# Mixing the last four tiles of a hybrid attention and feed-forward kernel in a (token, stream) row layout

## The edit

For the last four tiles x is loaded so that a partition holds a (token, stream) pair: 128 partitions are 32 tokens with their four streams of 1024 elements, and four such groups (k) make a tile. One block-diagonal 128x128 f32 matrix, with a 4x4 block for each token, then gives all four output streams of 32 tokens in one product of 1024 columns: two instructions for a group, 32 for the four tiles. The coefficients lie with one token on a partition; four products with a 0/1 matrix (`spread`) copy them to the four partitions of each token, and VectorE picks those of the partition's own stream with a mask (`quad`) and a sum. VectorE builds the block-diagonal matrices from a 0/1 matrix and the coefficients. The stream sum is done with matrices of the same kind (`gather` times a scale), in the same number of products as before. GpSimd builds `spread` and `gather`. The branch output, times its four post coefficients, is written by ScalarE to `zs`, stored to DRAM and read back in the new layout; VectorE adds it to the product and the bias in one instruction for each group, 16 in all. The output leaves in 16 stores of 512 KB in place of 8 of 1 MB.

```diff
-    tin = [at("tin0", [128, D], F32, 6 * KB), at("tin1", [128, D], F32, 22 * KB),
-           xbuf[:, 0, :], xbuf[:, 1, :]]
-    tout = [at("tout0", [128, D], F32, 38 * KB), at("tout1", [128, D], F32, 54 * KB),
-            xbuf[:, 2, :], tin[0]]
-    ysb = at("ysb", [128, 4, 1024], F32, 70 * KB)
-    dpre = at("dpre", [128, 16, 128], F32, 191.75 * KB)
-    dmix = at("dmix", [128, 2, 8, 128], F32, 199.75 * KB)
+    xr = [at("xr0", [128, 4, 1024], F32, 6 * KB), at("xr1", [128, 4, 1024], F32, 22 * KB),
+          at("xr2", [128, 4, 1024], F32, 125 * KB), at("xr3", [128, 4, 1024], F32, 141 * KB)]
+    zs = [at("zs0", [128, D], F32, 38 * KB), at("zs1", [128, D], F32, 54 * KB)]
+    zr = [at("zr0", [128, 4, 1024], F32, 87 * KB), at("zr1", [128, 4, 1024], F32, 157 * KB),
+          at("zr2", [128, 4, 1024], F32, 70 * KB), at("zr3", [128, 4, 1024], F32, 38 * KB)]
+    spread = at("spread", [128, 4, 128], F32, 191.75 * KB)
+    gather = at("gather", [128, 4, 128], BF16, 193.75 * KB)
+    wmix = at("wmix", [128, 4, 4, 32, 4], F32, 194.75 * KB)
+    wpre = at("wpre", [128, 2, 4, 128], F32, 202.75 * KB)
+    selp = at("selp", [128, 4, 4, 4], F32, 103 * KB)
+    apre = at("apre", [128, 4, 4], F32, 103 * KB + 256)
+    cft = at("cft", [128, 4, 5, 4], F32, 103 * KB + 512)
+    selc = at("selc", [128, 4, 20, 4], F32, 104 * KB)
+    coef = at("coef", [128, 4, 4, 5], F32, 106 * KB)
+    quad = at("quad", [128, 4], F32, 6112)
...
+        z_rows = z_d.rearrange("t (i c) -> (t i) c", c=1024)
+        y_rows = y.rearrange("t (i c) -> (t i) c", c=1024)
         for u in range(4):
-            for k in range(2):
-
-                sp.wait_ge(s_tm, 10 * u + 8 + 2 * k)
-                sp.dma_start(y[128 * (4 + u):128 * (5 + u), 2048 * k:2048 * (k + 1)],
-                             tout[u][:, 2048 * k:2048 * (k + 1)]).then_inc(d_to, 16)
+            sp.wait_ge(s_yc, u + 1)
+            sp.dma_start(z_d[128 * u:128 * (u + 1), :], zs[u % 2][:]).then_inc(d_zs[u % 2], 16)
+            sp.wait_ge(d_zs[u % 2], 16 * (u // 2 + 1))
+            if u == 1:
+                sp.wait_ge(d_xo[out_slot(11)], 16 * stores_of_slot(11))
+            sp.dma_start(zr[u][:], z_rows[512 * u:512 * (u + 1), :]
+                         .rearrange("(s m) c -> m s c", m=128)).then_inc(d_zr[u], 16)
+        for u in range(4):
+            for k in range(4):
+                sp.wait_ge(s_tm, 4 * u + k + 1)
+                row = 512 * (4 + u) + 128 * k
+                sp.dma_start(y_rows[row:row + 128, :], zr[u][:, k, :]).then_inc(d_to, 16)
         for k in range(3):
             sp.wait_ge(d_xo[k], 16 * sum(1 for u in range(12) if out_slot(u) == k))
-        sp.wait_ge(d_to, 16 * 8)
+        sp.wait_ge(d_to, 16 * 16)
...
+        g.wait_ge(s_mm, NEV)
+        g.memset(spread[:], 1.0)
+        g.memset(gather[:], 1.0).then_inc(s_qd, 1)
+        g.wait_ge(s_qd, 1)
+        g.affine_select(out=spread[:], in_=spread[:], compare_op=ALU.is_ge, fill=0.0,
+                        base=0, pattern=[[128, 4], [1, 128]], channel_multiplier=-4)
+        g.affine_select(out=gather[:], in_=gather[:], compare_op=ALU.is_ge, fill=0.0,
+                        base=0, pattern=[[128, 4], [-4, 128]], channel_multiplier=1
+                        ).then_inc(s_qd, 1)
+        g.wait_ge(s_qd, 2)
+        g.affine_select(out=spread[:], in_=spread[:], compare_op=ALU.is_ge, fill=0.0,
+                        base=3, pattern=[[-128, 4], [-1, 128]], channel_multiplier=4)
+        g.affine_select(out=gather[:], in_=gather[:], compare_op=ALU.is_ge, fill=0.0,
+                        base=3, pattern=[[-128, 4], [4, 128]], channel_multiplier=-1
+                        ).then_inc(s_sp, 1)
+        x_rows = x3_d.rearrange("t (j c) -> (t j) c", c=1024)
         for u in range(4):
             g.wait_ge(d_xst[u], 16 * 16)
             g.wait_ge(d_xst[u + 4], 16 * 16)
@@ -690,7 +736,8 @@
                 g.wait_ge(d_xo[out_slot(10)], 16 * stores_of_slot(10))
             if u == 3:
                 g.wait_ge(d_xo[out_slot(9)], 16 * stores_of_slot(9))
-            g.dma_start(tin[u][:, :], x3_d[128 * (4 + u):128 * (5 + u), :]).then_inc(d_ti[u], 16)
+            g.dma_start(xr[u][:], x_rows[512 * (4 + u):512 * (5 + u), :]
+                        .rearrange("(s m) c -> m s c", m=128)).then_inc(d_ti[u], 16)
...
+        def spread_pre():
+            pe.wait_ge(s_sp, 1)
+            pe.wait_ge(s_hp, 1)
+            pe.wait_ge(s_lx, 4)
+            for k in range(4):
+                ins = pe.matmul(psR[:, k, 0:32], spread[:, k, :],
+                                hpp[:].rearrange("p a k n -> p (a k n)"),
+                                start=True, stop=True)
+            ins.then_inc(s_rd, 1)
+
+        def spread_coef():
+            pe.wait_ge(s_hc, 4)
+            pe.wait_ge(s_ac, 1)
+            for k in range(4):
+                ins = pe.matmul(psR[:, k, :], spread[:, k, :],
+                                cft[:].rearrange("p a k n -> p (a k n)"),
+                                start=True, stop=True)
+            ins.then_inc(s_rd, 1)
+
         def stream_sum(u):
 
             if u == 0:
@@ -909,32 +975,31 @@
                 pe.wait_ge(s_xh, 12 + u - 1)
             pe.wait_ge(s_pd, u + 1)
             pe.wait_ge(d_ti[u], 16)
-            for n in range(4):
+            for half in range(2):
+                for k in range(4):
+                    ins = pe.matmul(psD[u % 2][:, 512 * half:512 * (half + 1)],
+                                    wpre[:, u % 2, k, :],
+                                    xr[u][:, k, 512 * half:512 * (half + 1)],
+                                    start=(k == 0), stop=(k == 3))
+            ins.then_inc(s_px, 1)
+
+        def mix_streams(u):
+            pe.wait_ge(s_wm, u + 1)
+            for k in range(4):
+                n = 4 * u + k
+                if n == 0:
+                    pe.wait_ge(s_xh, 16)
+                if n == 2:
+                    pe.wait_ge(s_xe, 16)
+                if n == 3:
+                    pe.wait_ge(s_yc, 4)
+                if n >= 4:
+                    pe.wait_ge(s_tm, n - 3)
                 for half in range(2):
-                    c0 = 1024 * n + 512 * half
-                    ins = pe.matmul(psD[u % 2][:, 512 * half:512 * (half + 1)],
-                                    dpre[:, 4 * u + n, :], tin[u][:, c0:c0 + 512],
-                                    start=(n == 0), stop=(n == 3))
-            ins.then_inc(s_px, 1)
-
-        def mix_streams(u):
-
-            if u == 0:
-                pe.wait_ge(s_xh, 16)
-            if u == 1:
-                pe.wait_ge(s_yc, 4)
-                pe.wait_ge(s_lx, 4)
-                pe.wait_ge(s_xe, 16)
-            if u >= 2:
-                pe.wait_ge(s_tm, 10 * (u - 1))
-            pe.wait_ge(s_md, u + 1)
-            for k in range(2):
-                for n in range(4):
-                    for half in range(2):
-                        c0 = 1024 * n + 512 * half
-                        ins = pe.matmul(psD[2 * (u % 2) + k][:, 512 * half:512 * (half + 1)],
-                                        dmix[:, u % 2, 4 * k + n, :], tin[u][:, c0:c0 + 512],
-                                        start=(n == 0), stop=(n == 3))
+                    ins = pe.matmul(psD[n % 4][:, 512 * half:512 * (half + 1)],
+                                    wmix[:, u, k].rearrange("p t i -> p (t i)"),
+                                    xr[u][:, k, 512 * half:512 * (half + 1)],
+                                    start=True, stop=True)
                 ins.then_inc(s_tp, 1)
 
         def branch(t16):
@@ -976,12 +1041,14 @@
                 yield stream_t_due(t16) + 2.0
                 branch(t16)
             yield START[4] + 30.0
+            spread_pre()
             stream_sum(0)
             for u in range(4):
                 if u < 3:
                     stream_sum(u + 1)
                 stream_transposes(12 + u)
                 branch(12 + u)
+            spread_coef()
...
         def last_tiles():
-            act.wait_ge(s_hp, 1)
-            act.wait_ge(s_mm, NEV)
-            for u in range(4):
-                for n in range(4):
-                    ins = act.activation(dpre[:, 4 * u + n, :], ident[:], AF.Identity,
-                                         scale=hpp[:, u, 0, n:n + 1])
+            act.wait_ge(s_ac, 1)
+
+            def weights(u):
+                if u >= 2:
+                    act.wait_ge(s_px, u - 1)
+                for k in range(4):
+                    ins = act.activation(wpre[:, u % 2, k, :], gather[:, k, :], AF.Identity,
+                                         scale=apre[:, k, u:u + 1])
                 ins.then_inc(s_pd, 1)
+
+            act.wait_ge(s_sp, 1)
+            weights(0)
+            weights(1)
             for u in range(4):
                 act.wait_ge(s_px, u + 1)
                 act.wait_ge(s_tx, 12 + u)
                 act.activation(xp_bf[:], psD[u % 2][:], AF.Identity, bias=mb4[:, u:u + 1],
```

(142 more changed lines are left out.)

## The program it belongs to

```python
def ffn(x, W_res, W_pre, W_post, H_res_base, H_pre_base, H_post_base, gate, W_branch):
    ...
    H_res = sinkhorn_log(H_res_logits)          # 50 iterations, 4x4 per token
    H_pre = softmax(H_pre_logits)
    H_post = softmax(H_post_logits)
    g = sigmoid(gate)[0]
    H_res = (1.0 - g) * I + g * H_res
    x_streams = x.reshape(B, T, 4, 1024)
    x_pre = einsum('btnc,btn->btc', x_streams, H_pre)
    y = x_pre @ W_branch
    x_mixed = einsum('btij,btjc->btic', H_res, x_streams)
    y_distributed = einsum('btc,btn->btnc', y, H_post)
    return (x_mixed + y_distributed).reshape(B, T, 4096)

x = x + attention(layernorm(x))
x = x + ffn(layernorm(x))
x = x + (layernorm(x) @ weight.T + bias)
x = x + ffn(layernorm(x))
```

## The kernel as it stood

| | us |
|---|---|
| median of 3 runs | 2361.76 |
| lowest, highest | 2358.61, 2387.13 |
| the profiled execution | 2356.66 |
| its span on the slowest core (core 2) | 2354.8 |
| spans of the 8 cores | 2344.2 to 2354.8 |
| PE busy in the span | 2162.5 (92%) |
| DVE busy | 1582.8 (67%) |
| ACT busy | 1168.9 (50%) |
| the last eviction's product ends, about | 2195 |
| coefficients of the last four tiles ready | 2289.8 |

### Profiler output for the unedited kernel

One profiled execution on the slowest core, in us unless ns is written; L12 is line 12 of the kernel. 1 busy time (PEld: TensorE's weight loads), 2 busy tenths in 40 slices (PEclk: granted clock), 3 DMA queues, 4 the chain that ended last, 5 costly groups with the idle time before them and its releaser, 6 DMA issues.

```text
span 2354.8 us, 49018 instructions; the slowest of 8 cores (2344.2 to 2354.8 us)
## 1 busy us (share of the span) xinstructions
PE 2162.5 (92%) x18039; PEld 1311.4 (56%) x18320; DVE 1582.8 (67%) x3072; ACT 1168.9 (50%) x1604; POOL 134.8 (6%) x235
## 2 busy tenths in 40 slices
PE   4889899999998999998899999999999999999749
PEld 3778655666776777776554444454444444444313
DVE  5888545567777777777311038986788848874587
ACT  4889633455666566666432221575235542433323
POOL 0000111111111111100000000000000000000000
PEclk8999999999999999999999999999999999999879
DMA  9999699999999999999667687797867877597403
GB/s 259 312 296 300 130 126 114 119 122 121 120 121 117 121 121 122 121 109 109 203 208 214 216 257 234 214 299 247 279 204 236 282 246 254 177 311 247 161 1 143
DMA packets 172457, 447.00 MB, mean 190 GB/s; under 512 B 11360, under 2 KB 11520, under 8 KB 158976
## 3 DMA queue, kind: packets, MB, share of 16 engines
q0 software_dynamic: 56800, 164.85, 44.9%
q1 hardware_dynamic: 115424, 279.00, 37.8%
HBM read 482.80 MB, written 136.32 MB: 263 GB/s over the span
## 4 chain that ended last, share of the span: by engine, by line
PE 69%; DVE 13%; DMA 7%; issue 5%; ACT 5%; SPq 0%; DVEq 0%; ACTq 0%; POOLq 0%
PE psm L850 30%; PE psq L748 17%; PE pss L773 7%; PE pv L789 7%; DVE bn L1348 3%; PE psD L935 2%; DMA xt<-xk 2%; DVE probs L1399 2%; PE psy L950 2%; ACT ln_bf L1035 1%; DMA wsl<-wo_bf_d 1%; PE psF L874 1%; DMA wkv_bf<-wkv 1%; ACT q_bf L1061 1%; DVE Tb L1539 1%
## 5 line engine op out<-in xcount | busy, mean ns | idle before, releaser
L850 PE MATMUL psm<-wsl,actT 128*128 128x512 bf16 x3984 | 912.2, 381 | 14.6 <-DMA wsl<-wo_bf_d 4.7
L1399 DVE TENSOR_TENSOR probs<-pss,mask 128x1024 f32<-128x1024 f32 (+6 forms) x585 | 534.3, 938 | 190.5 <-PE pss L773 166.6
L850 PEld LDWEIGHTS psm<-wsl,actT 128*128 128x128 bf16 x4096 | 389.0, 98 | 456.9 <-issue 25.5
L1083 ACT ACTIVATE probsT<-probs 128x1024 bf16<-128x1024 f32 (+1 forms) x436 | 454.6, 1046 | 370.6 <-DVE probs L1399 363.6
L748 PE MATMUL psq<-lnT_own,wq_bf 128*128 128x512 bf16 x1883 | 474.8, 381 | 14.7 <-DMA wq_bf<-wq 3.1
L789 PEld LDWEIGHTS pv<-vt,probsT 128*128 128x128 bf16 x3446 | 228.6, 98 | 109.1 <-issue 24.4
L789 PE MATMUL pv<-vt,probsT 128*128 128x129 bf16 x3446 | 269.8, 221 | 18.4 <-ACT probsT L1083 7.4
L1412 DVE TENSOR_TENSOR xs<-psm,xs 128x512 f32<-128x512 f32 x128 | 87.4, 686 | 293.9 <-PE psm L850 195.9
L1099 ACT ACTIVATE xb<-xs,nm 128x512 bf16<-128x512 f32 x128 | 92.1, 720 | 377.5 <-DVE xs L1412 377.2
L773 PE MATMUL pss<-q_bf,kfm 128*128 128x128 bf16 x3446 | 265.3, 220 | 14.5 <-ACT q_bf L1061 7.7
L748 PEld LDWEIGHTS psq<-lnT_own,wq_bf 128*128 128x128 bf16 x2048 | 184.6, 98 | 159.9 <-issue 10.4
(11 more groups left out here) (167 smaller groups left out, 1752.8 us busy)
## 6 DMA issues: line engine op xcount, KB each, us to landing
wsl<-wo_bf_d SPq DMA_DIRECT2D x64, 1024.0 KB, 7.9
wsl<-wbt_bf_d SPq DMA_DIRECT2D x64, 1024.0 KB, 8.2
xt<-xk SPq DMA_DIRECT2D x48, 1024.0 KB, 8.9
wq_bf<-wq POOLq DMA_DIRECT2D x128, 256.0 KB, 11.0
wo_bf_d<-wo POOLq DMA_DIRECT2D x32, 1024.0 KB, 14.8
wbt_bf_d<-wbt POOLq DMA_DIRECT2D x32, 1024.0 KB, 16.8
x_d<-xs SPq DMA_DIRECT2D x128, 256.0 KB, 8.9
xbuf<-x_d POOLq DMA_DIRECT2D x14, 2048.0 KB, 12.4
```

Source lines behind the costliest of these rows:

```text
L850: ins = pe.matmul(psm[t][:], actT[st % 2][:, f, 128 * t:128 * (t + 1)], wsl[k % 4][:, ff, :], start=(f == 0), stop=(f == NF - 1 and st < 2))
L1083: act.activation(probsT[:, n % 3, 0:w], probs[:, n % 2, 0:w], AF.Exp, scale=SLOPES[h]).then_inc(s_ex, 1)
L1399: ins = v.tensor_tensor(probs[:, n % 2, 128 * pos:128 * (pos + cnt)], pss[n % 2][:, 128 * pos:128 * (pos + cnt)], mask[:, 128 * b:128 * (b ...
```

## Forecast, written ahead of the run

VectorE's 16 additions were taken as the limit: 2289.8 + 0.8 + 6.1 + 20.5 = 2317.2 us, plus 2 and 3 for stores, span end 2322, 33 us earlier; from about 2361 that gives 2328 us, range 2319 to 2340.

## On the chip

The edit saved 1.2% of the run time.

The kernel after takes 2331.39 us (median of 4 runs, 2329.77 the lowest), the kernel before 2360.19 beside it; the ratio is 0.9881, with a 95% interval of 0.9842 to 0.9919: 1.2% faster. One execution of the kernel after, in which all cores of one die were granted a lower TensorE clock (2661.9 us), is left out of the ratio.

The account below looks back on a forecast made before the run.

Parts of the forecast that it names:

- the number of products: Mixing of the last four tiles on TensorE: products fall from 128 to 32, at 0.43 us each 14 us.
- a slow start: First mixing products: about 2 us more because TensorE starts slow after its idle stretch (29.4 against 27.6 for the first 64).
- The limit that was named: Mixing of the last four tiles: VectorE becomes the limit, 16 additions of 128x1024 at 1.28 us, 20.5 us.
- 5 us behind the last addition: Stores at the span's end: 8.4 MB leave at 409 GB/s; 2 us of backlog and 3 for the last half megabyte.
- The lead: Ahead of the additions: spreading products 2.4 us, selection and sum 1.1, weight builds 2.6; 6.1, plus 0.8 in the Sinkhorn chain.
- The way of the branch output through DRAM: Last tile: ready near 2277 us, wanted by VectorE at 2312; store and load of 2 MB at 12.6 us each hide between.
- GpSimd's masks: Strongest way to slower: masks cost 12 us for each of six steps, hold the Sinkhorn chain some 57 us: 2385.
- More than 2%: Whole kernel: faster by over 2% would need 47 us; chance 0.03.

## Review

### Why the prediction was right on the time and wrong on the limit

**The main cause.** The mixing of the last four tiles is bounded by TensorE's f32 products before and after the change, and the change halves them: the unbroken piece of products shrinks from 56.8 us (128 records) to 29.8 (64 records). This is a gain of 27.0 us; 1.85 us of it are lost by a longer lead (4.53 us from the coefficients to the first product in place of 2.68), and 1.2 are won back in the last store (3.0 us behind the last addition in place of 4.2). The sum is 26.4, and the stretch from the coefficients to the end of the span fell from 65.1 to 38.7 us.

**Halving the products needs a lighter VectorE.** In the kernel before, VectorE needs 12.1 to 12.2 us a tile, 49 in all, close behind the products. With half of the products alone the kernel before won 9.4 us and then waited for VectorE; with VectorE's work cut alone it won nothing; with both it won 23.7 us. The change does both at once: one product makes all four output streams of 32 tokens, and VectorE is left with one addition of 1.28 us a group, 20.5 us in all.

**The step that failed: the number of products.** The forecast let the products fall from 128 to 32, at 0.43 us each, 14 us and 2 more for a slow start. But 128 is the number of records in the trace and 32 the number of instructions in the source, and each f32 product leaves two records: 64 instructions became 32, 128 records became 64. The products so take 29.8 us and not 16. The forecast had both counts before it: two output streams in each of four tiles, each the sum of 4 products in each of two halves, are 64 instructions beside x128 in the chain. The x of a matmul row counts records, not instructions as the text ahead of the forecast has it. The Trainium skill, in the section TensorE Precision Notes of the page FP8 and Floating Point Precision, says that true FP32 makes four passes through the array. The trace agrees: an f32 product of 128x512 takes 0.86 us (two records of 0.43) at the full clock, and 16 bf16 products of that shape took 3.61 us, 0.23 each.

**The limit that was named was the wrong one.** From the miscount followed that VectorE's 16 additions, 20.5 us, would set the pace. They took 20.5 us, as predicted, but with 9.1 us of waiting for TensorE before and between them, one every 1.72 us. Two runs settle it. With half of the products in the kernel after, VectorE's wait fell to 1.0 us and the last addition came 9.3 us earlier. With 16 copies of 0.43 us added to VectorE the stretch grew by 0.3 us. The last addition was forecast at 2317.2 us and ended at 2326.3, 9.1 us late, nearly all of it the products.

**What softened the error.** The forecast put 5 us behind the last addition, for stores that fall behind at 409 GB/s. At one store of 512 KB every 1.72 us (305 GB/s) they did not, and 3.0 us were enough. The reasoning itself held: where half of the products let VectorE go at its own pace, the DMA rate stood near 400 GB/s and the span ended 5.3 us behind the last addition. So the end of the span was forecast at 2322 and came at 2329.3. The gain was put at 33 us and was 25.5 between the two profiled spans, 28.8 between the medians. The time was forecast from 2361 us before, while the profiled execution before took 2356.66; that brought the forecast of 2328 within 3.4 us of the measured median of 2331.39. That the time lies so close is in part luck: the products were put 14 us too short, but as the limit had been put at VectorE's 20.5 us, the last addition came only 9.1 late; 2.0 of these were won back in the stores, and the higher time before covered most of the rest.

**The lead.** Forecast were 0.8 us of delay in the Sinkhorn chain and 6.1 from the coefficients to the first addition. The coefficients came 0.9 us later in the profiled execution, though 0.6 of that was there before the Sinkhorn iterations began; the selection put into the chain delayed it by 0.3. The four weight builds took 2.5 us, the selection and the sum 1.0 and the spreading products 2.0, beside estimates of 2.6, 1.1 and 2.4; but three of the weight builds run beside the first products and are not in the chain. Instead the first addition waits for the first group of products at the lower clock, and begins 8.4 us after the coefficients. Seven records took 5.33 us there (0.76 each, granted clock 0.56 from 2295 to 2300 us) after 17.5 us without work ahead of the spreading; seven at 0.43 take 3.0, so the 2 us that the forecast allowed for a slow start were about right. The Trainium skill names the two levels, 1.2 and 2.4 GHz, in the section What's actually happening of the page TensorE: Matmul & The Clock Gate; the trace agrees with 0.50 in the spreading and 1.00 from 2300 us on.

**Right.** The way of the branch output through DRAM hides: it was read back in 2 MB loads issued up to 2289.5 us, and no addition waited for anything but TensorE. GpSimd's masks, the way to a slower kernel, took 0.5 to 0.6 us a step and were done at 2198.8 us, 12 us before VectorE read the products made with them (2211.25 us). More than 2% was out of reach, since the mixing stretch was 65.1 us and 38.8 remain.

### What to carry to other kernels

Count the work of an engine in one unit: divide the records of a trace by the instructions that the source issues before pricing a change by instructions. When two engines stand close behind each other, a cut on one is worth only the distance to the next (9.4 us here), a cut on the next alone is worth nothing, and both together are worth their full size; look for the change that relieves both. A limit named in a forecast can be tried cheaply by adding work to that engine: if the time does not move, it was not the limit.

### What the runs showed of the hardware that was not expected

A VectorE copy of 128x256 from PSUM to bf16 took 0.43 us, a third of an addition of 128x1024 (1.28), where a quarter had been reckoned. Where every core stored one 512 KB piece every 1.2 us (the cores reach this stretch up to some 20 us apart, so not all at the same time), the core that was looked at moved 393 to 426 GB/s through it, and a store took 4.1 us to land in place of 2.7. Other cores moved less in part of it: from 2308 to 2313 us, each by the clock of its own span, cores 2, 3, 4 and 5 all were storing and moved 351 to 360 GB/s. Whether neighbouring cores slow each other there was not tried. After some twelve microseconds of unbroken products at the upper clock and then 5.6 us without work, TensorE started at the lower level again (granted clock 0.50).
